# The end of a transformer block: half 1 of the second layer in the ring tiles' other banks, last tiles divided, another order of the finishing passes

### What does this kernel compute?

```python
def _quantize_activations_groupwise(x):       # one batch image per group here
    for g in range(NUM_GROUPS):
        ag = x[g * gs:(g + 1) * gs]
        gamma = jnp.max(jnp.abs(ag))
        xq = xq.at[g * gs:(g + 1) * gs].set(jnp.clip(ag * QB / (gamma + EPS), -QB + EPS, QB - EPS))

def _bitlinear(x, W, b):
    Wb = _binarize_weights_groupwise(W)       # signs
    y = jnp.einsum('btc,oc->bto', x, Wb) + b
    return _quantize_activations_groupwise(y)

h = _bitlinear(x, W1, b1)                     # 384 -> 1536
h = jax.nn.gelu(h, approximate=False)
out = _bitlinear(h, W2, b2)                   # 1536 -> 384
...
t = t + _L0_ffn_ref(_ln_t(t), L0_ffn_W1, L0_ffn_b1, L0_ffn_W2, L0_ffn_b2)
x = _from_tokens(t, x)
```

### What does the change do?

Half 1 of the second layer no longer takes ring tiles in turn but writes the other bank of the three tiles that half 0 has, with semaphores of its own (`fb_done`, `y2_ready`). The last tile of the second layer (`m = 2`, half 1) is computed, evicted and reduced in two pieces of 256 columns, the second of them in the first bank of its ring tile, once half 0 has been read from there. The last tile of the first layer is evicted and reduced in two pieces as well. In the finishing passes all passes of one tensor operand ("above", "both") stand ahead of the four additions on VectorE ("below"), and GpSimd starts its two additions when both shared tiles are clipped. The stores of the shared tiles are issued by ScalarE instead of the sync engine.

```diff
-LATE = [("gam", 0)] + [("fb", m, f) for f in range(2) for m in range(KC)] + [("gam", 1)]
+LATE = [("gam", 0)] + [("fb", m) for m in range(KC)] + [("gam", 1)]
-FINISH = (("above", 0), ("above", 1), ("below", 0), ("both", 2), ("below", 1), ("above", 3), ("both", 4), ("below", 3),
-          ("above", 5), ("below", 5))
+FINISH = (("above", 0), ("above", 1), ("both", 2), ("above", 3), ("both", 4), ("above", 5), ("below", 0), ("below", 1),
+          ("below", 3), ("below", 5))
+PIECES = [(m, f, slice(f * HALF, (f + 1) * HALF)) for m, f in OUTS[:-1]]
+PIECES += [(KC - 1, 1, slice(HALF + n * HALF // 2, HALF + (n + 1) * HALF // 2)) for n in range(2)]
+def bank_of(n):
+    at = PIECES[n][2]
+    return at if n < len(PIECES) - 1 else slice(at.start - HALF, at.stop - HALF)
...
-        for n, (m, f) in enumerate(OUTS):
-            if n in SHARED_OUTS:
-                sp.wait_ge(S["shared_out"], SHARED_OUTS.index(n) + 1)
-            else:
-                sp.wait_ge(S["out_ready"], OWN_OUTS.index(n) + 1)
+        for i, n in enumerate(OWN_OUTS):
+            m, f = OUTS[n]
+            sp.wait_ge(S["out_ready"], i + 1)
             sp.dma_start(out_v[:, m, half(f)], t[:, m, half(f)]).then_inc(S["out_done"], 16)
...
-            pool.wait_ge(S["shared_clipped"], i + 1)
+            pool.wait_ge(S["shared_clipped"], len(SHARED_OUTS))
             nc.gpsimd.tensor_tensor(t[:, m, half(f)], t[:, m, half(f)], y2[:, m, half(f)], ALU.add)\
...
-        def second_layer(f, ms):
-            bufs = [taken(pe, ("fb", m, f)) for m in ms]
+        def second_layer(pieces):
+            bufs = []
+            for n in pieces:
+                m, f, at = PIECES[n]
+                if f == 0:
+                    buf, done = taken(pe, ("fb", m))
+                else:
+                    buf, done = tiles[PLACE["fb", m][0]], S["fb_done"]
+                if n == len(PIECES) - 1:
+                    read(pe, ("fb", m))
+                bufs.append((m, f, at, buf[:, bank_of(n)], done))
             for k in range(FK):
-                n = f * FK + k
                 for s in range(2):
-                    pe.wait_ge(S[("hh_ready", "hl_ready")[s]], n + 1)
-                    for m, (buf, done) in zip(ms, bufs):
-                        last = nc.tensor.matmul(buf[:, 0:HALF], w2t[:, k, m * P:(m + 1) * P], h[n][:, s, :],
+                    pe.wait_ge(S[("hh_ready", "hl_ready")[s]], bufs[0][1] * FK + k + 1)
+                    for m, f, at, buf, done in bufs:
+                        src = h[f * FK + k][:, s, at.start - f * HALF:at.stop - f * HALF]
+                        last = nc.tensor.matmul(buf, w2t[:, k, m * P:(m + 1) * P], src,
                                                 start=k == 0 and s == 0, stop=k == FK - 1 and s == 1)
...
-        second_layer(0, range(KC))
-        second_layer(1, range(KC - 1))
-        second_layer(1, range(KC - 1, KC))
+        second_layer(range(KC))
+        second_layer(range(KC, 2 * KC - 1))
+        for n in range(2 * KC - 1, len(PIECES)):
+            second_layer([n])
...
-            nc.scalar.activation(y[:, o, f, :], buf[:, 0:HALF], ACT.Identity, bias=b1s[:, o:o + 1])\
-                .then_inc(done, 1)
+            parts = 2 if (o, f) == (FK - 1, 1) else 1
+            for n in range(parts):
+                at = slice(n * HALF // parts, (n + 1) * HALF // parts)
+                nc.scalar.activation(y[:, o, f, at], buf[:, at], ACT.Identity, bias=b1s[:, o:o + 1])\
+                    .then_inc(done if n == parts - 1 else S["y_part"], 1)
...
+        for i, n in enumerate(SHARED_OUTS):
+            m, f = OUTS[n]
+            act.wait_ge(S["shared_out"], i + 1)
+            act.dma_start(out_v[:, m, half(f)], t[:, m, half(f)]).then_inc(S["out_done"], 16)
...
         def first_max(o, f):
+            if (o, f) == (FK - 1, 1):
+                dve.wait_ge(S["y_part"], 1)
+                largest(y[:, o, f, 0:HALF // 2], 0, f * FK + o)
+                read(dve, ("fa", o, f))
+                largest(y[:, o, f, HALF // 2:], 0, f * FK + o + 1)
+                return
...
-        for f in range(2):
-            for m in range(KC):
-                read(dve, ("fb", m, f))
-                largest(y2[:, m, half(f)], 1, f * KC + m)
-        scale_of(1, 2 * KC)
+        for n, (m, f, at) in enumerate(PIECES):
+            if f == 0:
+                read(dve, ("fb", m))
+            else:
+                dve.wait_ge(S["y2_ready"], n - KC + 1)
+            largest(y2[:, m, at], 1, n)
+        scale_of(1, len(PIECES))
```

More of the change, by code:

```diff
@@ L207, in program @@
     flag, hi, lo = (sbuf(n, [P, 1]) for n in ("flag", "hi", "lo"))
-    am = sbuf("am", [P, 2, 2 * FK])
+    am = sbuf("am", [P, 2, 2 * FK + 1])
     am1, gam, ge, sc = (sbuf(n, [P, 2]) for n in ("am1", "gam", "ge", "sc"))
@@ L286, in program @@
              "s_ready0", "s_ready1", "bound", "g_ready", "hh_ready", "hl_ready", "clipped", "out_ready", "scaled",
-             "shared_clipped", "shared_out",
+             "shared_clipped", "shared_out", "y_part", "fb_done", "y2_ready",
              "out_done")
@@ L923, in first_out, with second_out @@
                 act.wait_ge(S["late_in"], 48)
-            nc.scalar.activation(y[:, o, f, :], buf[:, 0:HALF], ACT.Identity, bias=b1s[:, o:o + 1])\
-                .then_inc(done, 1)
[L927 to L930, removed]
+            parts = 2 if (o, f) == (FK - 1, 1) else 1
[3 more added lines that the diff above has]
+                    .then_inc(done if n == parts - 1 else S["y_part"], 1)
+        def second_out(n):
+            m, f, at = PIECES[n]
+            if f == 0:
+                buf, done = filled(act, ("fb", m))
+            else:
+                buf, done = tiles[PLACE["fb", m][0]], S["y2_ready"]
+                act.wait_ge(S["fb_done"], n - KC + 1)
+            nc.scalar.activation(y2[:, m, at], buf[:, bank_of(n)], ACT.Identity, bias=b2s[:, m:m + 1]).then_inc(done, 1)
         for s in free:
@@ L967, in _ @@
                     .then_inc(S["g_ready"], 1)
-        for f in range(2):
-            for m in range(KC):
-                second_out(m, f)
+        for n in range(len(PIECES)):
+            second_out(n)
         act.wait_ge(S["s_ready1"], 1)
@@ L1208, in _ @@
             does[kind](*at)
-        scale_of(0, 2 * FK)
+        scale_of(0, 2 * FK + 1)
         dve.wait_ge(S["flag_in"], 16)
```

### What does the profiler show before the change?

One profiled execution on the slowest core, in us unless ns is written; L12 is line 12 of the kernel. 1 busy time (PEld: TensorE's weight loads), 2 busy tenths in 40 slices (PEclk: granted clock), 3 DMA queues, 4 the chain that ended last, 5 costly groups with the idle time before them and its releaser, 6 DMA issues.

```text
span 360.3 us, 4510 instructions; the slowest of 8 cores (357.1 to 360.3 us)
## 1 busy us (share of the span) xinstructions
PE 312.9 (87%) x1696; PEld 123.8 (34%) x1696; DVE 274.8 (76%) x402; ACT 195.8 (54%) x253; POOL 106.9 (30%) x97
## 2 busy tenths in 40 slices
PE   0458968999999998999899999789999999898960
PEld 0117323442322332232232433234354554543420
DVE  6987777769669677988989799645719775599947
ACT  3646330154455374667768777886543665696020
POOL 6805520022022022288603887165002010000003
PEclk9995998999999999999899999999989999999995
DMA  6919999100000892807944600000000000000004
GB/s 120 268 21 220 240 213 194 5 0 1 2 0 1 162 217 58 264 1 132 208 95 140 191 2 1 2 0 2 0 0 2 0 2 0 2 2 0 0 0 175
DMA packets 11941, 26.50 MB, mean 74 GB/s; under 512 B 6864, under 2 KB 8912, under 8 KB 10896
## 3 DMA queue, kind: packets, MB, share of 16 engines
q1 hardware_dynamic: 9616, 24.22, 28.8%
q10 hardware_dynamic: 2304, 2.00, 2.5%
HBM read 24.47 MB, written 1.70 MB: 73 GB/s over the span
## 4 chain that ended last, share of the span: by engine, by line
PE 63%; DVE 10%; ACT 10%; DMA 8%; issue 4%; ACTq 2%; SPq 2%; DVEq 0%
PE acc L693 11%; PE ring L760 9%; PE ring L778 9%; PE ring L677 8%; DMA bias<-tab 6%; PE ring L627 6%; PE ring L740 5%; PE ring L659 4%; PE ring L647 4%; ACT zp L866 3%; ACT xn L904 3%; DMA bias<-L_conv_mlp_b 2%; PE acc L584 2%; DVE ring L1043 2%; ACTq L853 1%
## 5 line engine op out<-in xcount | busy, mean ns | idle before, releaser
L1043 DVE CUSTOM_DVE_ANT_1 ring<-ring,bias 128x1024 f32<-128x1024 f32 x64 | 77.6, 1239 | 11.7 <-PE ring L659 9.8
L866 ACT ACTIVATE zp<-zp 128x1024 f32<-128x1024 f32 x64 | 66.1, 1050 | 22.4 <-issue 10.4
L693 PE MATMUL acc<-zp,v 128*64 128x512 f32 x256 | 68.8, 620 | 2.6 <-ACT zp L866 2.6
L561 POOL TENSOR_TENSOR zp<-zp,bias 128x1024 f32<-128x1024 f32 x16 | 37.8, 2362 | 107.5 <-ACT zp L859 107.5
L1050 DVE TENSOR_TENSOR zp<-ring,bias 128x1024 f32<-128x1024 f32 x48 | 58.0, 1220 | 10.0 <-PE ring L677 8.9
L677 PE MATMUL ring<-qk 64*128 64x512 f16 x384 | 53.8, 382 | 0.5 <-DVE zp L1050 0.2
L659 PE MATMUL ring<-qk 64*128 64x512 f16 x128 | 35.5, 384 | 6.6 <-DVE qk L1020 2.3
L627 PE MATMUL ring<-xn,room 128*128 128x512 f16 x144 | 34.3, 387 | 0.7 <-DVE xn L363 0.7
L760 PE MATMUL ring<-xn,room 128*128 128x512 f16 x144 | 31.7, 379 | 0.0
L677 PEld LDWEIGHTS ring<-qk 64*128 64x128 f16 x384 | 17.1, 95 | 37.2 <-issue 12.5
L859 ACT ACTIVATE zp<-ring 128x1024 f32<-128x1024 f32 x16 | 16.4, 1023 | 18.6 <-PE ring L677 16.9
(11 more groups left out here) (149 smaller groups left out, 436.7 us busy)
## 6 DMA issues: line engine op xcount, KB each, us to landing
bias<-tab SPq DMA_DIRECT2D x14, 952.0 KB, 18.5
room<-L_ffn_W SPq DMA_DIRECT2D x2, 2304.0 KB, 11.0
bias<-tab ACTq DMA_DIRECT2D x2, 952.0 KB, 16.2
room<-L_conv_qkv_w SPq DMA_DIRECT2D x1, 1728.0 KB, 11.8
t<-x SPq DMA_DIRECT2D x3, 512.0 KB, 7.2
out<-t SPq DMA_DIRECT2D x6, 256.0 KB, 2.0
qk<-L_conv_proj_w SPq DMA_DIRECT2D x2, 288.0 KB, 5.2
qk<-ct ACTq DMA_DIRECT2D x16, 1.0 KB
```

The lines of the kernel that those rows point to most:

```text
L561: nc.gpsimd.tensor_tensor(scores, scores, score_bias(u, j), ALU.add).then_inc(S["pool_added"], 1)
L693: last = nc.tensor.matmul(acc[SEAT * hh:SEAT * (hh + 1), f, :], v[:, j, 2 * p + hh, :], zp[:, (u * NT + j) % Z, hh, :], start=first, stop= ...
L866: nc.scalar.activation(probs(u, j), probs(u, j), ACT.Exp, scale=SCALE).then_inc(S["p_ready"], 1)
L1043: nc.vector.tensor_tensor_reduce(out=image(buf[:, :]), in0=image(buf[:, :]), in1=max_bias(u, hh, i), scale=1.0, scalar=-3.0e38, op0=ALU.ad ...
```

### How fast was the old version?

| what | value |
|---|---|
| time, median of 3 runs (362.02 to 362.83) | 362.83 us |
| the profiled execution's own time | 362.04 us |
| its span on the slowest core (8 cores: 357.1 to 360.3) | 360.3 us |
| busy: PE / DVE / ACT / POOL | 87% / 76% / 54% / 30% |
| mean granted TensorE clock of the cores, share of full speed | 0.957 to 0.962 |
| chain that ended last, by engine | PE 63%, DVE 10%, ACT 10%, DMA 8%, issue 4% |

### What was predicted before the run?

The prediction took TensorE to bound the second layer before the change, and the stores to limit the end after it. It summed 1.35 + 0.33 + 0.2 + 0.8 = 2.7 us, from 362.83 to 360.1 us, range 358.9 to 361.4 us.

### Faster or slower?

The edit hardly moved the run time (-0.32%).

The changed kernel takes 361.42 us (median; 361.15 to 361.72), the kernel before, run beside it, 362.70 us: ratio 0.9968, 95% interval 0.9955 to 0.9981. That is 1.28 us or 0.3% faster, where 2.7 us were forecast. The profiled execution has a span of 359.9 us on core 5; busy shares and the granted clock (0.956 to 0.961) are as they were.

What follows compares the result with a forecast made beforehand.

Steps and rivals of the forecast that it cites:

- the finish: Passes after the second scale: arithmetic ends nearly 2 us sooner, GpSimd's second addition (1.70 us) last; 0.8 us counted as saved.
- The wait for ring tiles: Second layer, between its halves: TensorE stands for some 1.39 us; half 1 in unused banks takes back 1.35 us.
- The divided last tile of the second layer: Behind the last product: eviction and reduction fall from 0.70 to 0.43 us each, 0.53 us saved less some 0.2 us.
- The allowance of 0.2 us for half-wide products: Second layer's last tile: some 0.2 us deducted because 48 half-wide products will not quite cost half of 218 ns each.
- The rival in which they cost as much as full ones: Second layer's last tile: weights loaded anew, 5.2 us more, 365.3 us; slower by over 0.3% had chance 0.04.
- The divided last tile of the first layer: Behind the first layer: the same division saves some 0.2 us, since its first part adds an eviction.
- The stores become the limit: Kernel's end: all six stores leave within some 2.5 us, so stores and not arithmetic limit the end; 0.8 us counted.
- The forecast's price of 0.70 us a store: Kernel's end: six stores keep the queues busy for 32.1% of 13 us, 4.2 us or 0.70 us each.

### Why was the prediction wrong?

The direction was right, and so was the mechanism of every gain ahead of the finish. The failed step is the finish: its arithmetic was to end nearly 2 us sooner after the second scale and the kernel to gain 0.8 us by it. In fact the arithmetic ends 0.32 us later (7.81 us instead of 7.49), because GpSimd's first addition stands still until VectorE has done all its passes, and the finish costs 0.35 us on the slowest core. With the old finish put back alone, the arithmetic takes 7.49 us again, and the kernel took 360.56 us. Of a miss of 1.4 us, 1.15 is this term. The main cause of the measured gain of 1.28 us is the wait of TensorE between the two halves of the second layer, which is gone: with the other banks alone, and nothing else of the change, the stretch from the first eviction to the last falls by 1.13 us, from 17.10 to 15.97, and the kernel took 360.75 us where the kernel before took 362.65.

Point by point:

- **The wait for ring tiles, forecast 1.35 us: right in mechanism, 1.07 to 1.13 measured.** The prediction read TensorE's wait as 1.39 us, since it took the start of ScalarE's first eviction for the end of half 0. That eviction starts when the first of three tiles is complete, and the last products of the other two still run behind it. The trace of the kernel before says so in the same place:

```profile
325.34 5.34 PE L778 MATMUL ring<-qk,room 128*128 128x512 f16 x24
330.29 1.85 ACT L929 ACTIVATE xo<-ring,b2s 128x512 f32<-128x512 f32 x3 [1.80 <-PE ring L778]
331.66 15.70 PE L778 MATMUL ring<-qk,room 128*128 128x512 f16 x72 [0.97 <-ACT xo L929]
```

  TensorE ends at 330.68 and stands still for 0.97 us, not for the 1.37 from 330.29 to 331.66. The chain of waits, from which the 1.39 was read, cuts the time at the semaphore that it follows, not at the engine's last instruction.

- **The divided last tile of the second layer, forecast 0.33 us: right, 0.42 measured.** Last eviction and reduction shrink from 0.69 us each to 0.48 and 0.42, with 0.48 us gone in all between the last eviction and the scale. The allowance of 0.2 us for half-wide products was too large: 24 of them take 2.62 us, 109 ns each, and the cost ahead of the eviction is 0.06 us. The rival in which they cost as much as full ones, with 5.2 us more, is out by that number.

- **The divided last tile of the first layer, forecast 0.2 us: 0.11 measured** (2.97 to 2.86 us from the last tile's eviction to the first Gelu). Two evictions take 0.84 us where one took 0.69, and that takes back part of the shorter reduction.

- **The finish, forecast as a gain of 0.8 us: the step that failed.** It let GpSimd's two additions run at 1.70 us each beside VectorE's four passes of two operands. They took 4.14 and 1.26 us. The 1.70 had a wait in it already, which shows in the timeline of the kernel before:

```profile
352.39 0.75 DVE L1231 SCALAR_TENSOR_TENSOR t<-xo,lo,t 128x512 f32<-128x512 f32 x1
352.56 1.70 POOL L573 TENSOR_TENSOR t<-t,xo 128x512 f32<-128x512 f32 x1 [59.95 <-DVE xo L1235]
353.06 1.49 DVE L1228 TENSOR_SCALAR xo<-xo,sc,hi 128x512 f32<-128x512 f32 x1
```

  VectorE's pass of two operands ends at 353.14, and the addition 1.12 us later, at 354.26; the one-operand pass then ends 0.29 us after that. Each engine stands still for the other, in both directions. In the kernel before, each addition had to wait for one two-operand pass only, and got in ahead of the one-operand pass behind it, although VectorE had started that one (353.06) before the pass ahead of it ended. The new order puts the four two-operand passes in a row, and there the addition did not get in: after the change VectorE is busy for 3.02 us from GpSimd's start, and the first addition ends 1.12 us behind that. When VectorE was made to wait until both additions were done, they took 2.71 us together instead of 5.36, and the arithmetic still needed 7.94 us (7.81 in the changed kernel, 7.49 before). VectorE's ten passes by themselves need some 5.47 us (6.67 with all additions on VectorE, less two of 0.60), and two additions of 1.12 to 1.26 us make 7.7 to 8.0 of it: nearly all of the arithmetic is one serial sum. Where no two parts overlap, another order can't shorten the sum; this one lost the little overlap that the old one had. The Trainium skill, "SBUF — State Buffer", section "Who interferes with whom", says that a VectorE operation with two SBUF inputs contends with a GpSimd operation that reads SBUF, and that the second one blocks fully. This case's traces agree with the full blocking: 1.12 us are left after the last pass that the addition waited for, in both orders. The page goes by who issues first; here four of the five passes that held the addition up started after it, so the measurement decides.

- **"The stores become the limit": not on the slowest core of the changed kernel, but close.** The last store there waits for GpSimd's last addition, and the span ends 2.48 us after it (2.45 before). On cores 2, 4 and 7 the end comes 2.94 to 3.15 us after it; what lengthens it there is not shown. With the additions moved to VectorE the stores did set the end: the arithmetic ended 1.14 us sooner and the slowest core's end only 0.22 us. The forecast's price of 0.70 us a store held on four cores there, and was too low for the others, with 0.83 us on the slowest core and 1.06 to 1.07 on the two worst. From the scale to the end that kernel needed 9.40 to 11.94 us, by core, where the kernel before needs 9.91 to 9.96. So even without any blocking this order of passes, in which the first store leaves 3.5 us after the scale instead of 1.7, won at most some 0.5 us on a core and lost up to 2.0.

Not settled: the exact price of the new finish in the median time. On the slowest core the traces give 0.35 us between the changed kernel and the one before, and 0.20 against the changed kernel with the old finish put back; core by core the former is 0.34 to 1.00 us. By the medians the old finish gains 0.86 us (360.56 against 361.42 us, taken in separate sessions). The medians of the kernels with the old finish put back and with the other banks alone lie 2.1 and 1.9 us under the kernel before, where their traces account for some 1.5 and 1.1; what the rest is stays open, and the intervals are wide enough to hold both.

### What carries over to other kernels?

Before an addition is given to GpSimd to run beside VectorE, see how much of its measured duration is left after the end of the VectorE pass that it waited for. If that rest is always the same (1.12 us here for every addition that waited, 1.26 for one that did not), the two engines take turns. Here none of three orders brought the arithmetic under 7.49 us, and less work did: 6.67 us with the additions on VectorE. To price a wait of TensorE take its own idle time (0.97 us here, where 1.07 to 1.13 came back), not the start of the instruction that the chain names. And a last stage that ends in stores is bounded twice: passes that are put ahead of all the stores make these leave late and close together (the first 3.5 us after the scale instead of 1.7).

### What did the runs show of the hardware that was not expected?

- A waiting GpSimd addition did not get in between two-operand passes of VectorE that followed each other without a gap: it was held up for 3.02 us by five passes, of which the last four, all of two operands, had started after it. Yet in the old order it got in between a two-operand pass and the one-operand pass behind it, which then took 1.49 us instead of 0.54. Whether the kind of the pass that follows decides it, no run tests.
- Products of 256 columns with their weights loaded anew each time (120 weight loads for 120 products in the second layer's last piece) run at 109 ns, half of 218 ns for 512; the granted clock was 1.00 there, the 2.4 GHz level.
- Six stores of 256 KB without gaps: with all additions on VectorE the end lay between 2.72 and 5.27 us behind the last addition, by core; the two worst cores, 0 and 1, had mostly 160 to 240 GB/s in their later slices with the engines 90% busy, while cores 6 and 7 had 350 to 400. The Trainium skill, "HBM Reference", section "Specifications (TRN2)", says that the two cores of a pair share their memory's bandwidth, and that each gets about 358 GB/s when both stream. That the two worst cores are neighbours fits the sharing, but they had less than that figure, and no run here tested the cause.
